# A decoder layer on one core: the tile order of TensorE in cross attention, the probabilities' places, and one table for the experts' results

### What is the reference?

```python
x = layernorm(x + self_attention(x))      # 16 heads of 64, over the 8 sequences at one position
x = layernorm(x + cross_attention(x, ctx))
x = layernorm(x + experts(x))

# cross attention, for each of 8 sequences: 512 queries, 1024 keys, 16 heads of 64
q = layer_norm(x) @ Wq;  k, v = split(layer_norm(ctx) @ Wkv);  k = rope(k, cos, sin)
attn = softmax(clip(q @ k.T * scale, -11, 11))
out = (attn @ v) @ Wo + bo

# experts: the 2 best of 8 for each of 4096 rows, and one shared expert for all rows
w = softmax(top2(x @ Wr + rb))
out = sum_e w_e * ((x @ W1[e]) * silu(x @ W3[e])) @ W2[e]  +  ((x @ Ws1) * silu(x @ Ws3)) @ Ws2
```

### What does the change do?

In cross attention TensorE goes tile by tile. `scores` makes one tile of scores (two full, two half-height matmuls); between two tiles of scores stand the value products of one tile, two tiles behind. The probabilities get a fifth place: `place(u)` gives tile u of a group the place (u + 2) mod 5, of which the fifth is a new buffer. The query's high and low parts are split into `QH` and `QL`, and `knat` is laid over the second half of `QH` and the fifth place. `pv_done` counts tiles. The side work is spread: `o_hi` of a pair goes from j = 3 of the next pair to j = 2 of the one after, `o_lo` from (0, 0) to (3, 0), `o_scaled` from (3, 0) to (3, 1), the reciprocal's quarters stand one at each of four tiles, the normalisation goes by two rows' tiles at a time instead of four, `context_lo` from (0, 1) to (1, 0), GpSimd's inverse root one step later.

In the experts there is one table of totals. `take` of a dense unit adds the layer's input at once, SP writes the sums into the table (`store_dense`), and `send` adds each routed result to its row by an accumulating indirect transfer, which waits until the one before has landed. `add_dense`, `both`, the second half of the table and two of `goals`' instructions are gone. At the end SP and ScalarE's queue each load half of the 8 chunks of totals straight into `y`.

TensorE in the pair loop, at the turn from one pair of heads to the next. L837 is a full-height and L845 a half-height score matmul, L958 a value product, L865 `sums`, L857 `queries`; the first rows are the before's first step after the queries.

The diff, cut to its core:

```diff
+        QH = sb("b_QH", [P, 2, 2, B], F32R)
+        fifth = sb("b_fifth", [P, 2 * B])
+        QL = sb("b_QL", [P, 2, B], F32R)
-        def at_step(j, a):
-            return 2 * ((j + 1) % 2) + a
+        def unit(p, j, a):
+            return (p * 4 + j) * 2 + a
+        def place(u):
+            n = (u + 2) % 5
+            return probs[:, n, :] if n < 4 else fifth[:, :]
...
-                                if (g, p, j) == (1, 0, 0):
+                                if (g, p, j) == (1, 0, 1):
                                     pool.wait_ge(var_ready, 2 * b + 2)
                                     pool.tensor_tensor(rs[:, :], ve[:, :], mhalf[:, :], ALU.pow)...
...
-            def scores(pe, b, g, p, j):            # both tiles: 4 full matmuls, then 4 half-height ones
+            def scores(pe, b, g, p, j, a):         # one tile: 2 full matmuls, then 2 half-height ones
...
                             for j in range(4):
-                                if j < 3:
-                                    scores(pe, b, g, p, j + 1)
-                                elif p + 1 < PG:
-                                    scores(pe, b, g, p + 1, 0)
+                                ahead = (p, j + 1) if j < 3 else (p + 1, 0)
+                                if ahead[0] < PG:
+                                    scores(pe, b, g, *ahead, 0)
...
                                 for a in range(2):
                                     t = 2 * j + a
+                                    if a and ahead[0] < PG:
+                                        scores(pe, b, g, *ahead, 1)
                                     pe.wait_ge(clipped, b * (16 * PG) + step(g, p, j) * 2 + a + 1)
...
-                                mm.then_inc(pv_done, 1)
+                                    mm.then_inc(pv_done, 1)
...
-                                    if (p, j) >= (0, 2):
-                                        before = step(g, p, j) - 2
-                                        act.wait_ge(pv_done, b * (8 * PG) + before + 1)
-                                        act.wait_ge(acc_ready, b * (16 * PG) + before * 2 + a + 1)
+                                    u = unit(p, j, a)
+                                    if u >= 5:
+                                        act.wait_ge(pv_done, b * (16 * PG) + g * (8 * PG) + u - 4)
+                                        act.wait_ge(acc_ready, b * (16 * PG) + g * (8 * PG) + u - 4)
...
-                                if j == 3 and p:
-                                    o_hi(b, g, p - 1)
+                                if j == 2 and p >= 2:
+                                    o_hi(b, g, p - 2)
+                        o_hi(b, g, PG - 2)
...
-                                    if 0 < p < PG - 1 and at == (3, 0):
-                                        o_scaled(p - 1)
-                                    if p:
-                                        quarters = {(1, 0): (0,), (2, 0): (1,), (2, 1): (2, 3)}
...
+                                    if p and at in ((1, 0), (2, 0), (2, 1), (3, 0)):
+                                        inverse(p - 1, ((1, 0), (2, 0), (2, 1), (3, 0)).index(at))
+                                    if p >= 2 and at == (3, 0):
                                         o_lo(p - 2)
+                                    if 0 < p < PG - 1 and at == (3, 1):
+                                        o_scaled(p - 1)
...
+                def store_dense(c):
+                    sp.wait_ge(y_drained, 2 * c + 2)
+                    sp.dma_start(totals(c), dense[c]).then_inc(totals_in, 16)
...
+                for c in range(CH - 1):
+                    store_dense(c)
                 sp.wait_ge(scattered, 16 * 2 * NT)
                 load_rows(0)
                 load_rows(1)
+                store_dense(CH - 1)
...
                 def send(j):
                     pool.wait_ge(y_drained, DENSE + j + 1)
+                    if j:
+                        pool.wait_ge(sent[(j - 1) % 2], 16 * TT * ((j - 1) // 2 + 1))
+                    else:
+                        pool.wait_ge(totals_in, 16 * CH)
                     for t in range(TT):
                         pool.indirect_dma_start(
                             out=ys[:, :], out_offset=...,
-                            in_=yr[:, j % 2, t, :], in_offset=None).then_inc(sent[j % 2], 16)
+                            in_=yr[:, j % 2, t, :], in_offset=None, compute_op=ALU.add).then_inc(sent[j % 2], 16)
...
-                def both(c):
-                    pool.wait_ge(x_in[c], 48)
-                    pool.tensor_tensor(dense[c], dense[c], other[c], ALU.add).then_inc(pooled, 1)
...
-                    dve.scalar_tensor_tensor(goal[:, 0, :], eid, own, second_at[:, :], ALU.not_equal, ALU.mult)
...
-                    chained(dve.tensor_tensor(at, at, dense[c], ALU.add))
+                    dve.wait_ge(x_in[c], 32)
```

More of the change, by code:

```diff
@@ L999, in q_hi @@
                         own = slice(hh * HD, (hh + 1) * HD)
-                        ins = act.activation(QQ[own, n % 2, hh, 0, :], bank(key)[own, :], ACT.Copy)
+                        ins = act.activation(QH[own, n % 2, hh, :], bank(key)[own, :], ACT.Copy)
                     ins.then_inc(qh_ready, 1)
@@ L1337, in experts @@
         dense = [over("dense", c, 0) for c in range(CH)]
-        other = [raw[:, 0, c, :].rearrange("p (t d) -> p t d", d=D) if c < 2 else over("other", c, 1) for c in range(CH)]
         wr = sb("c_wr", [P, KD, E])
@@ L1501, in _ @@
                     sp.wait_ge(sent[k], 16 * TT * ((TILES + 1 - k) // 2))
-                for c in range(CH):
-                    sp.wait_ge(dense_added, c + 1)
-                    sp.dma_start(dense[c], results(0, c)).then_inc(x_in[c], 16)
+                for c in range(0, CH, 2):
+                    sp.dma_start(y[:, c * CT:(c + 1) * CT, 0:D], totals(c)).then_inc(x_in[c], 16)
                 for c in range(CH):
@@ L1582, in _ @@
                 for c in range(CH):
-                    both(c)
-                    if c:
-                        root(c - 1)
-                root(CH - 1)
+                    root(c)
             @block.tensor
```

131 lines of the change are left out of this document (55 added, 76 removed).

### What does the profiler show before the change?

How to read it: one execution, slowest core, us unless ns; L and a number is a source line. 1 busy time by engine, 2 the same in 40 slices (tenths; PEclk the granted TensorE clock), 3 DMA queues, 4 the chain that set the end, 5 groups by cost and what they waited for, 6 DMA issues and landing times. The chain is left out here.

```text
span 3217.3 us, 52631 instructions
## 1 busy us (share of the span) xinstructions
PE 2890.4 (90%) x17208; PEld 1966.5 (61%) x17256; DVE 2210.6 (69%) x3538; ACT 1433.4 (45%) x2076; POOL 1470.0 (46%) x1060
## 2 busy tenths in 40 slices
PE   6999999969999999999999999999899879999993
PEld 4888888844554454454454454454454449999992
DVE  3555555557768777678767777767767774598886
ACT  2222222253554553554554554554554532455553
POOL 1222222225445545545545545545545525466666
PEclk9999999989999999999999999999999989999996
DMA  9000000020010010010010010010010023266665
GB/s 255 14 15 14 15 14 15 14 66 8 14 39 10 14 41 7 14 41 7 14 41 7 14 41 7 14 41 7 14 41 7 14 79 117 101 210 222 225 223 192
DMA packets 137039, 180.91 MB, mean 56 GB/s; under 512 B 16992, under 2 KB 96864, under 8 KB 136736
## 3 DMA queue, kind: packets, MB, share of 16 engines
q1 hardware_dynamic: 115696, 143.74, 14.7%
q10 hardware_dynamic: 14224, 14.58, 1.7%
q0 software_dynamic: 6816, 18.75, 1.7%
HBM read 118.54 MB, written 41.71 MB: 50 GB/s over the span
## 5 line engine op out<-in xcount | busy, mean ns | idle before, releaser
L816 POOL TENSOR_SCALAR raw<-raw 128x1024 f32<-128x1024 f32 x512 | 737.7, 1441 | 452.8 <-ACT raw L1071 431.6
L1071 ACT ACTIVATE raw<-b_ps 128x1024 f32<-128x1024 f32 x512 | 498.7, 1020 | 398.3 <-PE b_ps L845 299.0
L1221 DVE TENSOR_TENSOR b_acc<-b_acc,raw 128x1024 f32<-128x1024 f32 x384 | 507.9, 1323 | 133.9 <-POOL raw L816 118.5
L958 PE MATMUL b_ps<-raw 128*64 128x512 f32 x2048 | 513.5, 617 | 43.4 <-POOL raw L816 43.0
L837 PE MATMUL b_ps<-b_QQ,b_KT 128*128 128x512 f32 x1024 | 334.9, 437 | 96.9 <-ACT raw L1071 92.6
L837 PEld LDWEIGHTS b_ps<-b_QQ,b_KT 128*128 128x128 f32 x1024 | 168.4, 191 | 336.4 <-ACT raw L1071 191.7
L802 POOL TENSOR_TENSOR b_QQ<-raw,b_QQ 128x512 fp32r<-128x512 f32 x128 | 165.5, 1293 | 390.6 <-ACT b_QQ L1025 390.6
L1664 PE MATMUL c_ps<-c_xT_l,c_w_h 128*128 128x256 f32 x1504 | 306.0, 287 | 8.6 <-DVE c_xT_l L1934 4.2
L958 PEld LDWEIGHTS b_ps<-raw 128*64 128x64 f32 x2048 | 121.3, 138 | 314.2 <-POOL raw L816 160.0
L1664 PEld LDWEIGHTS c_ps<-c_xT_l,c_w_h 128*128 128x128 f32 x1504 | 243.3, 192 | 14.4 <-issue 14.0
L1194 DVE RECIPROCAL b_r<-b_ps 128x128 f32<-128x128 f32 x256 | 234.6, 937 | 15.2 <-PE b_ps L865 13.7
(11 more groups left out here) (261 smaller groups left out, 6784.4 us busy)
## 6 DMA issues: line engine op xcount, KB each, us to landing
c_raw<-in_L_ffn_W_dram SPq DMA_DIRECT2D x117, 512.0 KB, 4.4
b_QQ<-b_QQ SPq DMA_DIRECT2D x128, 128.0 KB, 2.4
xs<-zeros ACTq DMA_DIRECT2D x1, 10140.0 KB, 66.6
c_xg<-xs SPq DMA_DIRECT2D x39, 260.0 KB, 5.8
b_rows<-in_ctx_dram SPq DMA_DIRECT2D x9, 1024.0 KB, 7.4
a_xt<-in_x_dram SPq DMA_DIRECT2D x72, 64.0 KB, 2.2
b_rows<-x SPq DMA_DIRECT2D x9, 512.0 KB, 7.0
x<-a_x1t SPq DMA_DIRECT2D x64, 64.0 KB, 1.9
```

The source lines that it names most:

```text
L816: pool.tensor_scalar(pr, pr, HI, LO, ALU.min, ALU.max).then_inc(clipped, 1)
L958: mm = pe.matmul(bank(key)[hh * HD:(hh + 1) * HD, :], V[:, t, (2 * p + hh) * HD:(2 * p + hh + 1) * HD], probs[:, at_step(j, a), hh * B:(hh ...
L1071: ins = act.activation(probs[:, at_step(j, a), :], both(key), ACT.Exp, scale=SCALE)
L1221: dve.tensor_tensor(total, total, pr, ALU.add).then_inc(acc_ready, 1)
```

### How fast was the old version?

| | |
|---|---|
| median of 3 runs | 3220.79 us (3215.07 to 3221.74) |
| the profiled execution, its own time | 3219.01 us |
| its span in the trace | 3217.3 us |
| TensorE busy | 2890.4 us (90%), 17208 instructions |
| VectorE busy | 2210.6 us (69%) |
| GpSimd busy | 1470.0 us (46%) |
| ScalarE busy | 1433.4 us (45%) |
| mean granted TensorE clock | 0.965 |

### Did it help?

The edit saved 1.1% of the run time.

| | before | changed |
|---|---|---|
| median (runs) | 3220.11 us (4) | 3183.47 us (4) |
| lowest to highest | 3215.07 to 3221.74 | 3179.14 to 3189.59 |
| profiled execution, its span | 3219.01, 3217.3 | 3189.59, 3187.8 |
| mean granted TensorE clock | 0.965 | 0.981 |

The changed kernel is faster, by a ratio of 0.989 (95% interval 0.987 to 0.991), some 37 us. Its profiled execution was the slowest of its four, so the two spans differ by less, 29.5 us.

A forecast was written before the change was run, and what follows sets the result against it. ScalarE's `o_hi` wait for `o_scaled` was taken to delay the exp and idle TensorE, the pair loops losing 216 us. Terms -24 + 10 - 10 - 17 = -41 on 3219.0 gave 3178, stated as 3179; range 3115 to 3225.

The forecast's parts named there:

- Switches of shape: Pair loops, TensorE: tile-by-tile order makes more runs of each matmul shape, 0.56 us more a step, 8.8 a loop.
- the 141 us: Pair loops: the added cost of TensorE's shape switches, 8.8 us a loop over 16 loops.
- The waits: Pair loops: two tiles ahead, five places and moved `o_hi` remove the 202.3 us `o_hi` wait and TensorE's 2.7 us idles.
- rest of the losses: Pair loops: waits still left after the change, 2.0 us a loop with g = 0 and 4.5 with g = 1.
- The term of the loops: All pair loops: switches added and waits reduced, 8 x (0.4 - 3.4) = -24 us.
- The experts' start: First routed units: row loads stand behind the last dense stores, so TensorE waits twice; +10 us (5 to 15).
- The routed units: Experts' routed part: VectorE loses two `goals` instructions and `add_dense`, shortening its chain; -10 us (-15 to 0).
- The half about `send`: Routed units: `send` waits for the previous send's landing; taken as free, binding only above one unit's 9.2 us extra.
- rival (d): Routed units: accumulating sends slower than a unit, 2 us more for 38 units, 76 us, giving 3255; chance 0.05.
- the prediction's own list: Trace signs of being wrong: g = 1 loops at 88 or above, GpSimd standing at `send`, or a tile taking 1.85.
- the last sends' +1.5: End of the sends: the last waits for the one before and its adds may be slower; +1.5 us.
- The tail: Kernel's end: chunks take 2.4 us instead of 4.44 without `both` and VectorE's add; -17 us including the last sends.

### Why was the prediction right, and where its terms were not?

3179 was forecast, 3183.5 measured. By its own steps:

- **Switches of shape.** Right within 0.02: a tile 2.10 for 2.11, +0.54 a step for 0.56, the half-height pair's fixed part 0.20 for 0.21. What the 141 us cost the kernel is half of it, 67 us: against the two-tile order TensorE is busy for 107 us more in the loops and idle for 40 less, of which 34 are waits for the clips (19.3 for 53.7). The prediction set the 141 against the waits and did not ask what the waits would be without the switches.
- **The waits.** Right for `o_hi` and the rest of the losses: 79.9 a loop for 80.4, and 84.4 for 85.2. The term of the loops was -24, measured -33.7; the difference lies nearly all in the waits that stay, since the loops came out 0.5 and 0.8 shorter than their sums. The reason was only half right: the prediction gave the gain to three parts at once, two tiles ahead, five places and `o_hi`. The runs give 94 us to the move of `o_hi` and 7 to places and spread work, and show the order by tiles as a loss.
- **The experts' start.** +10, measured 9.0 and 1.2, with the two waits foreseen (2 to 4, and 6 us) at 2.28 and 5.97.
- **The routed units: the step that failed.** -10 was forecast, +7.0 measured. The half that VectorE was to give is borne out (-14 with plain sends). The half about `send` was not: of what an accumulating transfer takes, the prediction said "at 0 extra it is free, and at more than one unit's 9.2 us it would bind", and the sum took nothing. What counts is the whole period of the chain: from the first issue to the second 1.9, the second's landing 7.3, the handing over 0.7, which is 9.9 in the rows above and 9.7 on average (339.7 / 35), against some 9.1 without it (318.6 / 35). It is rival (d)'s mechanism at 21 us in this stretch instead of 76. By the prediction's own list, GpSimd standing at `send` was a sign of being wrong, and it stands there for 76.6 us in all. The same chain made the last sends' +1.5 into +7.1.
- **The tail.** -18.6 forecast without the last sends' +1.5, -20.4 measured; 31 us from the loads to the end forecast, 29.0 measured.

The errors: -10 in the loops, +17 in the routed units, +6 at the last sends, -2 in the tail, some +11 together, which is the distance of the profiled execution's -29.5 from the forecast's -41. The median lies 6 us below that execution, so the sum came out nearer than its terms: partly luck.

### What carries over to other kernels?

A wait belongs to whoever stands behind it in the list: look for side work that waits in front of the producer that TensorE needs, move that one instruction first and alone, and only then reorder the bound engine. A gain in a bundle of changes is read from a table of two by two, not from the sum: here one part of the bundle brought 94 us and another took 67 of them back. For a chain of dependent transfers the price is its period (9.7 us here: issues, landing of the last, handing over) against the cadence without it (9.1), and the list's median over all transfers (4.5) hides it; a second destination took the wait away, at the price of adding the two tables at the end.

### What did the runs show of the hardware?

- A run of matmuls of another shape costs 0.195 us when nothing waits (eight score matmuls: 1.78 us in two runs, 2.17 in four); a single half-height pair takes 0.43. These are rows at a granted clock of 1.00.
- An accumulating indirect transfer of 128 KB takes GpSimd 1.56 us to issue, where a plain one takes 0.97, lands after 4.5 us at the median and 8.2 at most against 2.4 and 3.6, and adds 96 software packets a transfer (14304 against 6816 in the kernel, by 78 transfers). The second of two issued 1.9 us apart lands some 7 us after its issue begins, the second of two plain ones after 2.4. Beside accumulating sends the loads of the weights land after 6.4 us, in the same kernel with plain sends after 4.2.
- TensorE's idle times at the turns cost granted clock on top: an estimated 43 us beside 54 us of waits with `o_hi` back, 51 beside 85 in the kernel before. After an idle time of 1.02 us the clock stayed at 1.00, after one of 2.49 it was 0.76 over 7 us.
